# Per-token head attention: score products summed on TensorE by identity matmuls for seven of eight tiles

**Profiler page.** One profiled execution on the slowest core, in us unless ns is written; L12 is line 12 of the kernel. 1 busy time (PEld: TensorE's weight loads), 2 busy tenths in 40 slices (PEclk: granted clock), 3 DMA queues, 4 the chain that ended last, 5 costly groups with the idle time before them and its releaser, 6 DMA issues.

```text
span 695.8 us, 8286 instructions
## 1 busy us (share of the span) xinstructions
PE 535.0 (77%) x2697; PEld 325.5 (47%) x2697; DVE 450.1 (65%) x931; ACT 307.0 (44%) x438; POOL 284.8 (41%) x654
## 2 busy tenths in 40 slices
PE   4689899999769856332259964789999984899997
PEld 4355445454335534221144744445555433576566
DVE  6484888887081799999883556688888825410013
ACT  2434677776546421012425222357676763513321
POOL 4787858878878788788202000311111100000000
PEclk9798999999999955555568967899999999799999
DMA  8000030000040100000070000000000000000001
GB/s 243 16 7 23 12 118 5 6 5 4 5 154 4 48 2 2 2 1 1 17 257 1 1 0 0 1 0 1 1 0 1 1 1 0 1 1 0 1 0 35
DMA packets 16857, 17.06 MB, mean 25 GB/s; under 512 B 12000, under 2 KB 14800, under 8 KB 16336
## 3 DMA queue, kind: packets, MB, share of 16 engines
q10 hardware_dynamic: 3552, 9.76, 4.4%
q1 hardware_dynamic: 13264, 6.78, 3.7%
HBM read 14.84 MB, written 0.59 MB: 22 GB/s over the span
## 4 chain that ended last, share of the span: by engine, by line
PE 61%; DVE 24%; ACT 7%; issue 5%; DMA 2%; ACTq 1%; DVEq 0%
PE psum L543 9%; PE psum L531 9%; PE psum L567 9%; PE psum L585 8%; PE psum L515 7%; PE psum L356 5%; PE psum L598 4%; DVE nmx L1056 4%; DVE ws L1093 3%; ACT ws L1359 2%; DVE ws L1129 2%; DVE oT L1110 2%; DVE tmp L1135 2%; PE psum L477 1%; DMA ws<-in_skew_tail 1%
## 5 line engine op out<-in xcount | busy, mean ns | idle before, releaser
L1056 DVE TENSOR_REDUCE nmx<-psum 128x1 f32<-128x512 f32 x256 | 173.7, 689 | 44.0 <-PE psum L543 41.7
L1359 ACT ACTIVATE ws<-psum 128x1024 f32<-128x1024 f32 x128 | 130.2, 1023 | 57.3 <-PE psum L515 55.6
L543 PE MATMUL psum<-km,q 128*128 128x512 f32 x256 | 114.3, 456 | 15.2 <-DVE nmx L1056 9.4
L543 PEld LDWEIGHTS psum<-km,q 128*128 128x128 f32 x256 | 49.5, 196 | 85.3 <-DVE nmx L1056 59.2
L515 PE MATMUL psum<-q,km 128*128 128x512 f32 x256 | 81.6, 403 | 5.6 <-DVE xe L1020 4.4
L1501 POOL TENSOR_SCALAR km<-k_tmp,neg_lo 128x512 fp32r<-128x512 f32 x16 | 25.1, 1567 | 134.4 <-DVE k_tmp L1036 133.7
L531 PE MATMUL psum<-ws 128*32 128x512 f32 x512 | 68.2, 604 | 9.0 <-ACT ws L1359 6.6
L356 PE MATMUL psum<-tB,WB 96*128 96x512 f32 (+1 forms) x92 | 71.9, 781 | 0.0
L567 PE MATMUL psum<-tA,WA 128*128 128x512 f32 (+1 forms) x120 | 66.3, 635 | 7.2 <-ACT G L1472 4.6
L1472 ACT ACTIVATE G<-psum 128x512 f32<-128x512 f32 (+1 forms) x60 | 35.6, 596 | 69.6 <-PE psum L356 69.6
L1513 POOL TENSOR_TENSOR inv<-prow,power 64x3 f32<-64x3 f32 x63 | 55.4, 879 | 17.7 <-DMA prow<-gv 13.2
(11 more groups left out here) (230 smaller groups left out, 880.0 us busy)
## 6 DMA issues: line engine op xcount, KB each, us to landing
ws<-in_skew_w ACTq DMA_DIRECT2D x1, 2048.0 KB, 8.1
WA<-in_wa SPq DMA_DIRECT2D x1, 1818.0 KB, 12.6
G<-in_ada ACTq DMA_DIRECT2D x3, 592.0 KB, 5.6
W<-in_w SPq DMA_DIRECT2D x1, 1440.0 KB, 16.2
ws<-in_wb SPq DMA_DIRECT2D x1, 1363.5 KB, 8.8
WA<-in_wa ACTq DMA_DIRECT2D x1, 952.0 KB, 7.5
W<-in_w ACTq DMA_DIRECT2D x2, 360.0 KB, 9.3
W<-in_wb ACTq DMA_DIRECT2D x1, 714.0 KB, 5.3
```

Of the source, the lines that this page charges most:

```text
L543: pe.matmul(o, q1[:, i % 2, qt * 128:(qt + 1) * 128], km[:, i % 3, c, :], start=True, stop=True).then_inc(filled[k], 1)
L1056: dve.tensor_reduce(nmx[:, g % 2, part * 4 + c:part * 4 + c + 1], o, AX.X, ALU.max, negate=True).then_inc(empty(job), 1)
L1359: act.activation(Pb[:, buf], psum[:, 2 * pr:2 * pr + 2, :], ACT.Exp, scale=float(D) ** -0.5).then_inc(empty(job), 1)
```

**Timings so far.**

| what | before |
|---|---|
| median of 3 runs | 705.29 us |
| the profiled execution | 697.56 us |
| its span in the profile | 695.8 us |
| PE busy | 535.0 us (77%) |
| DVE busy | 450.1 us (65%) |
| ACT busy | 307.0 us (44%) |
| POOL busy | 284.8 us (41%) |
| mean granted TensorE clock | 0.875 |
| DVE busy in 250 to 325 us | 14.59 to 14.93 us of every 15 us |
| TensorE clock granted in 250 to 340 us | 0.50 |

**Task.**

```python
# L1 attention, H = 16 heads of D = 9
qkv = (x @ qkv_w + qkv_b).reshape(n, t, 3, H, DH)
q, k, v = (qkv[:, :, 0], qkv[:, :, 1], qkv[:, :, 2])
attn = jnp.einsum('nthd,ntkd->nthk', q * scale, k)   # 16 x 16 per token
attn = jax.nn.softmax(attn, axis=-1)
out = jnp.einsum('nthk,ntkd->nthd', attn, v)
...
# L2
v = jax.nn.silu(cond) @ W.T + b
A = A.at[:, iu, ju].set(v).at[:, ju, iu].set(-v)     # 64 x 64, antisymmetric
R = expm(A)
```

**Change tried.** For tiles 0 to 6 VectorE writes the products with the channel outermost (d, h, k), and TensorE adds the nine slabs of 256 in PSUM, by nine matmuls with the identity. VectorE takes the maximum and the difference straight from PSUM, one tile later than the products; everything behind moves one tile later too, so the loop has one more round. Tile 7 is reduced on VectorE as before. ScalarE writes k in (d, k) order for the seven tiles. The second product buffer moves to another tile of memory, the layer-2 vectors, the norm bound and the four exponential steps stand in other places, one of the four within the score matmuls. The number of exponential steps in the loop is unchanged.

```diff
 def expm_steps(j):
-    return list(range(PER_TILE * (j - 3), PER_TILE * (j - 2))) if j >= 3 else []
+    return list(range(PER_TILE * (j - 3), PER_TILE * (j - 2))) if 3 <= j <= T else []
...
+SCORES_ON_PE = T - 1
...
-        prod = [ws[:, k * H * H * D:(k + 1) * H * H * D] for k in range(3)]
+        prod = [ws[:, 0:H * H * D], Gf[:, T * C:T * C + H * H * D], ws[:, H * H * D:2 * H * H * D]]
...
+            def head_scores(j, between):
+
+                pe.wait_ge(hprod_done, j + 1)
+                o = claim(("hs", j), 4)
+                for d in range(D):
+                    last = pe.matmul(o[:, 0:H * H], ident[:], prod[j % 2][:, d * H * H:(d + 1) * H * H], start=(d == 0), stop=(d == D - 1))
+                    if d == D - 1:
+                        last.then_inc(filled[4], 1)
+                    if d == D // 2:
+                        for k in between:
+                            exponential(k)
...
-                    norm_bound(0)
-                    for half in range(2):
-                        ada_vectors(2, half)
-                    gate_vectors(2)
-                    norm_bound(1)
-                    for j in range(T + 1):
-                        for k in expm_steps(j):
+                    for j in range(T + 2):
+                        steps = expm_steps(j)
+                        for k in steps[0:2]:
                             exponential(k)
-                        if 1 <= j < T - 3:
-                            head_values(j + 3)
+                        if j < SCORES_ON_PE:
+                            head_scores(j, steps[2:3])
+                        else:
+                            for k in steps[2:3]:
+                                exponential(k)
+                        if j == 0:
+                            for half in range(2):
+                                ada_vectors(2, half)
+                            gate_vectors(2)
+                        if j == 1:
+                            norm_bound(0)
+                            norm_bound(1)
+                        for k in steps[3:]:
+                            exponential(k)
+                        if 2 <= j < T - 2:
+                            head_values(j + 2)
...
+                    if j < SCORES_ON_PE:
+                        dve.tensor_tensor(prod[j % 2].rearrange("p (d h k) -> p d h k", d=D, h=H),
+                                          q.rearrange("p (h d) -> p d h", h=H).unsqueeze(3).broadcast_to([128, D, H, H]),
+                                          k.rearrange("p (d k) -> p d k", d=D).unsqueeze(2).broadcast_to([128, D, H, H]),
+                                          ALU.mult).then_inc(hprod_done, 1)
...
+                def less_maximum(j):
+
+                    S = hS[:, j % 4]
+                    if j < SCORES_ON_PE:
+                        o = full(dve, ("hs", j))[:, 0:H * H].rearrange("p (h k) -> p h k", h=H)
+                    else:
+                        o = S
+                        then(dve.tensor_reduce(S, prod[j % 2].rearrange("p (h k d) -> p h k d", h=H, k=H), AX.X, ALU.add))
+                    then(dve.tensor_reduce(hmax[:, j % 2], o, AX.X, ALU.max))
+                    dve.tensor_tensor(S, o, hmax[:, j % 2].unsqueeze(2).broadcast_to([128, H, H]),
+                                      ALU.subtract).then_inc(empty(("hs", j)) if j < SCORES_ON_PE else hs_done, 1)
+
+                for j in range(T + 2):
                     if j == 3:
                         exponential_start()
                     if j < T:
-                        S = hS[:, j % 4]
                         products(j)
+                    if j == 1:
+                        ada_vectors(2)
+                        generators()
                     if j == 2:
                         norm_bound()
-                        ada_vectors(2)
                     exponentials(j, 0)
-                    if j < T:
-                        if j >= 4:
-                            dve.wait_ge(ho_done, j - 3)
-                        dve.tensor_reduce(S, prod[j % 2].rearrange("p (h k d) -> p h k d", h=H, k=H), AX.X, ALU.add).then_inc(hsum_done, 1)
-                    if j == 1:
-                        generators()
+                    if 1 <= j < T + 1:
+                        less_maximum(j - 1)
                     exponentials(j, 1)
```

More of the change, by code:

```diff
@@ L289, in build @@
         lg_exp = sem("lg_exp")
-        hprod_done = sem("hprod_done")
+        hprod_done = sem("head_products_done")
         hsum_done = sem("hsum_done")
@@ L374, in gate_vectors @@
                 for b in range(B):
-                    k = 6 - (4, 4, 2)[n] * b
+                    k = 6 + (-4, -4, 1)[n] * b
                     o = claim(("gate", n, b), k)
@@ L1087, in products @@
                     dve.wait_ge(head_turned, j + 1)
-                    if j >= 2:
-                        dve.wait_ge(hsum_done, j - 1)
-                    if j == 1:
[L1091 to L1097, removed]
+                    q, k = psum[:, j % 4, 0:C], hk[:, j, :]
+                    if j < SCORES_ON_PE:
[4 more added lines that the diff above has]
+                    else:
+                        q, k = (a.rearrange("p (h d) -> p h d", h=H) for a in (q, k))
+                        then(dve.tensor_tensor(prod[j % 2].rearrange("p (h k d) -> p h k d", h=H, k=H),
+                                               q.unsqueeze(2).broadcast_to([128, H, H, D]),
+                                               k.unsqueeze(1).broadcast_to([128, H, H, D]), ALU.mult))
+                def less_maximum(j):
+                    S = hS[:, j % 4]
+                    if j < SCORES_ON_PE:
+                        o = full(dve, ("hs", j))[:, 0:H * H].rearrange("p (h k) -> p h k", h=H)
+                    else:
+                        o = S
[4 more added lines that the diff above has]
+                for j in range(T + 2):
                     if j == 3:
@@ L1111, in heads @@
-                    if j == 1:
-                        generators()
-                    exponentials(j, 1)
[L1114 to L1122, removed]
@@ L1123, in heads @@
-                    if j >= 1:
-                        pv = prod[2].rearrange("p (h d k) -> p h d k", h=H, d=D)
[L1125 to L1130, removed]
+                    if 1 <= j < T + 1:
+                        less_maximum(j - 1)
@@ new lines, in heads @@
+                    exponentials(j, 1)
+                    t2 = j - 2
+                    if j >= 2:
+                        S2 = hS[:, t2 % 4]
+                        dve.wait_ge(hp_done, t2 + 1)
+                        dve.tensor_reduce(hden[:, t2], S2, AX.X, ALU.add)
+                        pv = prod[2].rearrange("p (h d k) -> p h d k", h=H, d=D)
+                        vv = psum[:, t2 % 4, C:2 * C].rearrange("p (d k) -> p d k", d=D)
+                        if t2:
+                            dve.wait_ge(ho_done, t2)
+                        dve.tensor_tensor(pv, S2.unsqueeze(2).broadcast_to([128, H, D, H]),
+                                          vv.unsqueeze(1).broadcast_to([128, H, D, H]), ALU.mult).then_inc(empty(("hqkv", t2)), 1)
@@ L1131, in heads @@
                     exponentials(j, 2)
[L1132 to L1135, removed]
+                    if j >= 2:
+                        evacuated(dve, ("hqkv", t2))
+                        dve.reciprocal(hden[:, t2], hden[:, t2])
+                        dve.tensor_reduce(hO[:, t2, :].rearrange("p (h d) -> p h d", h=H), pv, AX.X, ALU.add).then_inc(ho_done, 1)
@@ L1136, in heads @@
                     exponentials(j, 3)
[L1137 to L1140, removed]
+                    if j >= 2:
+                        dve.wait_ge(ho_done, t2 + 1)
+                        o = hO[:, t2, :].rearrange("p (h d) -> p h d", h=H)
+                        dve.tensor_tensor(o, o, hden[:, t2].unsqueeze(2).broadcast_to([128, H, D]), ALU.mult).then_inc(head_norm, 1)
@@ L1141, in heads @@
+                    exponentials(j, 4)
                 dve.wait_ge(head_norm, T)
@@ L1399, in head_keys_out @@
                 o = full(act, ("hqkv", j))
-                act.activation(hk[:, j, :], o[:, C:2 * C], ACT.Copy).then_inc(head_keys, 1)
+                if j < SCORES_ON_PE:
+                    act.activation(hk[:, j, :].rearrange("p (d k) -> p d k", d=D),
+                                   o[:, C:2 * C].rearrange("p (k d) -> p d k", k=H), ACT.Copy).then_inc(head_keys, 1)
+                else:
+                    act.activation(hk[:, j, :], o[:, C:2 * C], ACT.Copy).then_inc(head_keys, 1)
                 act.wait_ge(head_keys, j + 1)
@@ L1408, in heads @@
                     head_keys_out(j)
-                for j in range(T + 1):
-                    if j == 2:
+                for j in range(T + 2):
+                    if j == 1:
                         gate_vectors(2)
@@ L1413, in heads @@
                         kept(k)
-                    if j < T:
-                        act.wait_ge(hs_done, j + 1)
```

(16 more changed lines are left out.)

**Estimate beforehand.** The prediction took VectorE to set the pace where the change acts. It took 17.8 us saved less 6 us of waits (3 at the start, 3 in tiles 3 to 5), about 12 us, giving 693 us, between 685 and 703.

**After the run.** New time over old: 1.0059, so slower.

The kernel takes 705.06 us (median of 20 runs) where the kernel before takes 700.6 us (20 runs): ratio 1.0059, 95% interval 1.003 to 1.0088. It is slower by half a per cent.

What follows compares the result with a forecast made beforehand.

Steps and rivals of the forecast that it cites:

- What VectorE saves: On VectorE, seven score-reduction passes removed, 7 x 2.54 = 17.8 us, all on the path that ends last there.
- The wait at the start: At the start VectorE waits for the layer-2 vectors, behind the scores of tile 0 on TensorE: 3 us taken off.
- the scores would have time to arrive: Maxima on VectorE move one tile later, so that scores from TensorE have time to arrive; no size given.
- The waits in tiles 3 to 5: A deduction of 3 us from the saving for waits in these tiles.
- Price of the score matmuls and the clock: Nine added matmuls per tile on TensorE: up to 9.7 us at half clock or 5.1 us at full clock.
- mostly the full clock: TensorE's clock during the long, dense score matmuls, expected mostly full: about 10 us of TensorE work per tile, not 14.7.
- The way to the other side: Clock stays at half, tiles 0 to 5 wait 2.5 us each for TensorE, about 708 us; slower by over 1%: 0.08.

**Why the prediction was wrong.**

**The cause of the outcome.** The head stage is the stretch from VectorE's first product of queries and keys to its last scaling by the denominators. The change took 17.2 us of work from VectorE there and gave it 21.1 us of new waits, so the stage grew from 102.1 to 106.0 us and the kernel from 700.6 to 705.06 us, ratio 1.0059 (1.003 to 1.0088). Of these waits 14.2 us are two early ones, with one row of TensorE's work as their cause, from 252.8 to 273.4 us: the scores of tile 0, the layer-2 vectors, the two gate jobs of layer 2, the scores of tile 1, the norm bound. VectorE stands 6.64 us until the layer-2 vectors are there. It stands another 7.53 us until the norm bound is there, and the scores of tile 1, which it needs next, were done only 0.3 us sooner. With the vector and gate jobs and their readers moved to the end of the stage and nothing else changed, the early waits fell to 1.9 and 2.2 us, the stage to 96.0 us, and the kernel came out faster than before, ratio 0.9915 (0.9872 to 0.9958). The Trainium skill, page "PSUM — Partial Sum Buffer", section "Engine vs sequencer instructions", says that matmuls start and complete in program order and that the queues of ScalarE and VectorE are strict first in, first out. This trace agrees: the norm bound's single pair of 0.38 us, behind all the others, was done only at 273.4 us.

**What VectorE saves.** Predicted 17.8 us for seven reductions of 2.54 us, all on the path. Right: busy time in the stage fell by 17.2 us, and it rose by 17.7 us again when the sums alone were put back on VectorE.

**The wait at the start.** This is the step that failed. The prediction saw that VectorE would wait for the layer-2 vectors behind the scores of tile 0, and took off 3 us. That wait measured 6.6 us. With the sums put back on VectorE, and so no score matmul ahead of the vectors, 3.8 us of it were still there: in the new order VectorE has little to do at the start but the products. The second wait of 7.5 us was not in the sum at all. The prediction held that with the maxima a tile later the scores would have time to arrive. But the scores of tile 1 stood behind the vectors and two gate jobs of 2.5 us each, then took 5.76 us themselves, and were done 18 us after their products. The term was 3 us against 14.2 us, which turns a gain of 10.3 us (17.2 less the 6.9 us of all other new waits) into a loss of 3.9 us.

**The waits in tiles 3 to 5.** Predicted 3 us. An exponential step is a few small matmuls on TensorE, then one VectorE operation. The third of each tile stands behind five score matmuls, and VectorE waits for it: 6.2 us in tiles 3 to 5 and 1.6 us more in tile 6. Put behind two of them, the third step did not wait in tile 3 but the fourth waited 1.90 us, and the stage was only 1.4 us shorter. The direction was right, the size half of what it was: 3 us against 6.2 us in these tiles.

**Price of the score matmuls and the clock.** The prediction's bound for the nine score matmuls of a tile was 5.1 us at full clock and 9.7 us at half, and it expected mostly the full clock. The bound held: nine matmuls took 4.15 us at a granted clock of 1.00, and the first five of a tile 4.61 us at 0.50. The stage's mean clock rose from 0.52 to 0.74 only. Windows of the kernel after (stretch, length, busy of TensorE, its weight loads, VectorE, ScalarE and GpSimd, then the granted clock), in order: scores of tile 0, layer-2 vectors, gate jobs, scores of tile 1, and the score matmuls of tiles 3 to 6:

```profile
252.81:256.96 4.15, 4.14 (x20) 3.68 (x20) 2.42 (x1) 0.00 (x0) 3.33 (x10) 1.00 0.02 2
257.00:262.00 5.00, 4.83 (x31) 4.51 (x30) 0.14 (x2) 0.00 (x0) 3.99 (x11) 0.84 0.02 2
262.28:267.31 5.03, 5.03 (x9) 2.00 (x9) 3.54 (x5) 0.41 (x1) 3.90 (x11) 0.50 0.02 3
267.31:273.07 5.76, 5.76 (x20) 4.57 (x20) 0.00 (x0) 2.11 (x3) 4.63 (x13) 0.71 0.01 1
...
285.75:290.36 4.61, 4.61 (x12) 3.24 (x14) 3.02 (x3) 0.30 (x1) 3.70 (x10) 0.50 0.03 5
290.91:292.97 2.06, 2.06 (x12) 1.57 (x11) 1.93 (x3) 0.00 (x0) 1.76 (x4) 0.96 0.01 1
297.91:301.99 4.08, 4.08 (x12) 3.09 (x14) 2.84 (x3) 0.31 (x1) 3.24 (x9) 0.58 0.01 1
309.32:313.93 4.61, 4.61 (x12) 3.25 (x14) 3.03 (x3) 0.30 (x1) 3.68 (x11) 0.50 0.02 1
321.54:325.62 4.08, 4.08 (x12) 3.03 (x13) 2.90 (x3) 0.60 (x2) 3.24 (x10) 0.58 0.01 0
```

Two of the rows are tile 3: its first five score matmuls (285.75 us) ran at half clock and the last four (290.91 us) near the full one. The last three rows are the first five of tiles 4, 5 and 6, at 0.58, 0.50 and 0.58. Ahead of them TensorE does only single exponential steps, and the clock came back within the score matmuls. An estimate from these rows: at the full clock five of the nine take 5/9 of 4.15 us, 2.3 us, so the low clock adds about 2.3, 1.8, 2.3 and 1.8 us in tiles 3 to 6. VectorE's waits for the third step there were 2.27, 1.68, 2.27 and 1.63 us. So these waits are about what the low clock costs; no run kept the clock up to test it. It has a part in the second early wait too: the scores of tile 1 took 5.76 us at a mean of 0.71, 1.6 us more than those of tile 0 at 1.00. The clock mattered as the prediction said, but "mostly the full clock" did not hold where VectorE waits.

**The way to the other side.** The prediction's alternative, 708 us, came near the measured time, by luck: it had the clock stay at half through all tiles. The clock did not, and most of the loss was in the order of the jobs. Nor does 708 us follow from its own terms, 15 us of waits against 17.8 us saved, which give about 702.5 us. The gate jobs and the scores of tile 1 had no term in it.

**What to carry to other kernels.**

Work given to an engine that looks half idle must be placed in its queue, not only added up: list what stands ahead of each result that the busy engine reads, and price that row of jobs in time. Jobs whose results are needed late should be issued late, and their readers too; here that alone was worth 10 us of stage. Moving work a tile later protects from a wait only where the waiting engine has other work in the meantime, and it had little at the start of the loop. Where two engines wait for each other in every tile, shifting one job within the tile can just move the wait: here it took off 1.4 us of stage and nothing that the time shows.

**What the runs showed of the hardware.**

TensorE's records were busy 5.03 of 5.03 us during the gate jobs, and yet the granted clock there was 0.50, the lower of its two levels (1.2 GHz); it had been 0.84 on average in the small vector matmuls just before. The clock was still 0.50 in the first 3.0 us of the score matmuls that followed and 0.95 in the 2.8 us behind. The scores of tile 0, busy 4.14 of 4.15 us, had run at 1.00 (2.4 GHz). The Trainium skill, page "TensorE: Matmul & The Clock Gate", section "What's actually happening", says that a gate passes half or all of the clock's pulses by how busy the engine has been of late. The trace agrees with the two levels; the busy time of the records did not tell which of them was granted.

The profiled executions reached the head stage, with the same instructions ahead of it, at 243.5 us (the kernel before), 250.2 us (the kernel after), and 250.8, 253.3, 248.7 and 249.5 us (the kernel after with the jobs moved late, with the exponential step earlier, with both, and with the sums back on VectorE). The kernel before has the smallest of the six, from its one profiled execution. Ten microseconds of spread lie ahead of the first edit, so the stage has to be read by itself.
